# Expert tiles with plain scatters, a deeper TensorE pipeline, and a new order of work behind the last scan

## The diff under test

The sums in HBM become one array with a row for every token-expert pair, so a scatter writes and adds nothing; the zeros and `x` are no longer put there. At the end the two rows of each token are loaded, added, and added to `x` in SBUF. Eight gathers lie ahead, and TensorE's gate and up products run two tiles ahead of the down products, in banks of their own (two for gate, three for up). In front, the second gating of the last scan goes ahead of the centering; shift and statistics of the first half of the tokens come between the output projection's two chunks; and the shared expert's products move ahead.

```diff
@@ mamba(), behind the last scan
-        roots = [self.ln_root(self.X, 0, TB, added)]
+        for t in range(TB):
+            self.ve_ln_stat(self.X, t)
         tail.product()
         tail.add()
         gated = tail.gate_second()
-        for t in range(TB):
-            self.ve_center(t, 1, 3)
         gated += tail.gate_first()
         out = self.pe_out(NL - 1, 1, gated, self.s_hs.at())
-        added += [self.ve_out(self.X, c, out[c]) for c in (2, 3)]
-        roots.append(self.ln_root(self.X, TB, NT, added[2:]))
-        shifted = [self.ve_shift(self.N, t, 1, 3, roots[0]) for t in range(TB)]
-        self.norm_root, self.x_root = self.ln_root(self.N, 0, TB, shifted[-1:]), roots[1]
+        self.ve_ln_aggr(0, TB)
+        root = self.po_ln_root(0, TB)
+        for t in range(TB):
+            self.ve_center(t, 1, 3)
+        shifted = [self.ve_shift(self.N, t, 1, 3, root) for t in range(TB)]
+        added.append(self.ve_out(self.X, 2, out[2]))
+        self.norm_root = self.ln_root(self.N, 0, TB, shifted[-1:])
+        added.append(self.ve_out(self.X, 3, out[3]))
+        self.x_root = self.ln_root(self.X, TB, NT, added[2:])
+        self.ve_neg_mean(0, TB, self.norm_root)
@@ experts(), the order of routing and shared expert
-            turn(0)
-            pe_logits(0, logits[0])
-            turn(1)
-            pe_logits(1, logits[0])
+            for c in (0, 1):
+                turn(c)
+            for c in (0, 1):
+                pe_logits(c, logits[0])
+            ac_silu_table()
+            for c in (0, 1):
+                pe_shared_up(c, 0, gates[c])
+                pe_shared_up(c, 1, ups[c])
...
             for c in (2, 3):
                 turn(c)
+            for c in (2, 3):
                 pe_logits(c, logits[1])
+            for c in (0, 1):
+                ve_shared_clip(c, gates[c])
+                ac_shared_silu(c, gates[c].left)
+            ve_top(0, logits[0])
+            for c in (0, 1):
+                ve_shared_hidden(c, ups[c])
             ve_top(1, logits[1])
             masks = ve_masks()
+            ac_second()
...
+            for c in (0, 1):
+                pe_shared_down(c, banks[c])
@@ the tiles
-            NG = 6
+            NG = 8
...
-                po.indirect_dma_start(sum_dram[j % 2], bass.IndirectOffsetOnAxis(dst[:, j:j + 1], 0), yo[j % NY][:], None,
-                                      compute_op=ALU.add).then_inc(*y_put[j % 2].up(16))
+                po.indirect_dma_start(y_dram, bass.IndirectOffsetOnAxis(dst[:, j:j + 1], 0), yo[j % NY][:], None).then_inc(
+                    *y_put[j % NY].up(16))
...
             for j in range(NTILE):
-                if j + 2 < NTILE:
-                    pe_tile_turn(j + 2)
-                    ve_tile_turn(j + 2)
-                if j + 3 < NTILE:
-                    ac_weights(j + 3)
-                if j + 1 < NTILE:
-                    pe_up(j + 1)
-                    ve_clip(j + 1)
-                    ac_silu(j + 1)
-                if j + 2 < NTILE:
+                if j + 3 < NTILE:
+                    pe_tile_turn(j + 3)
+                    ve_tile_turn(j + 3)
+                    ac_weights(j + 3)
+                if j + 2 < NTILE:
+                    pe_up(j + 2)
+                    ve_clip(j + 2)
+                    ac_silu(j + 2)
                     ve_weights_down(j + 2)
@@ the end
-                engine.dma_start(to[:, 4 * c:4 * c + 4, :].rearrange("p k d -> p (k d)"),
-                                 sum_dram[k][c * CH:(c + 1) * CH].rearrange("(p k) d -> p (k d)", p=P)).then_inc(
-                                     *y_in[c].up(16))
+                lo = i * TOK + c * CH
+                engine.dma_start(to[:, 4 * c:4 * c + 4, :],
+                                 y_dram[lo:lo + CH].rearrange("(k p) d -> p k d", p=P)).then_inc(*y_in[c].up(16))
...
-                ve.tensor_tensor(x, x, more, ALU.add).then_inc(*self.mod_v.up())
+                ve.tensor_tensor(y, y, more, ALU.add).then_inc(*mixed.up())
+                ve.wait_ge(*mixed.at())
+                ve.tensor_tensor(x, x, y, ALU.add).then_inc(*mixed.up())
```

More of the change, by code:

```diff
@@ L1466, in mamba @@
         added = [self.ve_out(self.X, c, tail.out[c]) for c in (0, 1)]
-        roots = [self.ln_root(self.X, 0, TB, added)]
+        for m in added:
+            ve.wait_ge(*m)
+        for t in range(TB):
+            self.ve_ln_stat(self.X, t)
         tail.product()
@@ L2503, in experts @@
             idf = sb("top_index_f", [P, NT, 8])
+            spare = sb("spare", [P, NT])
             e2, wt = sb("exp_second", [P, NT]), sb("weights", [P, 2 * NT])
@@ L2519, in experts @@
             src, dst = sb("row_from", [P, NTILE], U32), sb("row_to", [P, NTILE], U32)
-            other = sb("second_choice", [P, NTILE])
+            got = sb("moe_rows", [P, NT, D])
             shg, shu = sb("shared_gate", [P, TOK])[:], sb("shared_up", [P, TOK])[:]
-            NG = 6
+            NG = 8
             xg = [sb(f"tile_rows{s}", [P, 2 * D + 1]) for s in range(NG)]
@@ L2531, in experts @@
             n_dram = self.n_dram
[L2532 to L2539, removed]
+            y_dram = nc.dram_tensor("moe_out_rows", (2 * TOK + NTILE * P, D), F32, kind="Internal").ap()
+            (w_in, n_put, fixed, route, exp2, sh_silu, x_mm, x_out, w_copy, d_copy, up_mm, clip, gate,
+             hid, dn_mm, y_out, mixed, shared_gated) = (self.sig(n) for n in (
+                "experts_in", "normed_put", "route_const", "route", "exp_second_done", "shared_silu",
+                "x_mm", "x_out", "gate_up_copy", "down_copy", "gate_up_mm", "clipped", "gate_silu",
+                "hidden", "down_mm", "y_out", "mixed", "shared_gated"))
+            y_put = [self.sig(f"y_put{s}") for s in range(NY)]
             y_in = [self.sig(f"y_in{c}") for c in range(NC)]
@@ L2559, in po_constants @@
                     *fixed.up())
-                po.iota(trash[:], [[P, NTILE]], base=TOK + P, channel_multiplier=1,
+                po.iota(trash[:], [[P, NTILE]], base=2 * TOK + P, channel_multiplier=1,
                         allow_small_or_imprecise_dtypes=True).then_inc(*fixed.up())
@@ L2565, in po_constants @@
                 po.memset(first[:, :, 0:1], 0.0).then_inc(*fixed.up())
[L2566 to L2572, removed]
             def po_gate_shared():
@@ L2646, in ve_masks, with ac_silu_table @@
                 return route.at()
+            def ac_silu_table():
+                ac.activation(spare[:], self.half[:], ACT.Silu)
             def ac_second():
@@ L2655, in ve_weights @@
                 ve.wait_ge(*exp2.at())
[L2656 to L2660, removed]
+                ve.tensor_scalar(w2, e2[:], 1.0, None, ALU.add).then_inc(*route.up())
+                ve.wait_ge(*route.at())
+                ve.reciprocal(w1, w2).then_inc(*route.up())
+                ve.wait_ge(*route.at())
+                ve.tensor_tensor(w2, e2[:], w1, ALU.mult).then_inc(*route.up())
             def sp_weights():
-                sp.wait_ge(*weigh.at())
+                sp.wait_ge(*route.at())
                 for i in range(2):
@@ L2767, in ve_rows @@
                 ve.tensor_tensor(empty[:], empty[:], trash[:], ALU.mult).then_inc(*route.up())
-                ve.tensor_scalar(other[:], row[:], float(P + TOK), -float(TOK), ALU.is_ge, ALU.mult).then_inc(*route.up())
                 ve.wait_ge(*route.at())
-                ve.scalar_tensor_tensor(out=row[:], in0=row[:], scalar=-float(P), in1=other[:], op0=ALU.add,
+                ve.scalar_tensor_tensor(out=dst[:], in0=row[:], scalar=-float(P), in1=empty[:], op0=ALU.add,
                                         op1=ALU.add).then_inc(*route.up())
-                ve.wait_ge(*route.at())
-                ve.tensor_tensor(dst[:], row[:], empty[:], ALU.add).then_inc(*route.up())
                 return rows_from, route.at()
@@ L2781, in pe_shared_up @@
                           start=True, stop=True).then_inc(bank.full[0], 1)
[L2783 to L2790, removed]
             def ac_shared_silu(c, clipped):
@@ L2818, in pe_shared_down @@
                 mm.then_inc(bank.full[0], 1)
[L2820 to L2823, removed]
             def turn(c):
@@ L2832, in experts @@
             logits = [ring.take(b) for b in range(NB)]
-            gates, ups = {c: ring.take(2 + c) for c in (0, 1)}, {}
-            self.ve_neg_mean(0, TB, self.norm_root)
+            gates = {c: ring.take(i) for c, i in ((0, 2), (1, 3))}
+            ups = {c: ring.take(i) for c, i in ((0, 5), (1, 6))}
             apply_norm(range(TB), self.norm_root, range(4))
@@ L2838, in experts @@
             po_gate_shared()
-            sp_put_zeros()
             shifted = [self.ve_shift(self.N, t, 1, 3, self.x_root) for t in range(TB, NT)]
             root = self.ln_root(self.N, TB, NT, shifted[-1:])
-            turn(0)
-            pe_logits(0, logits[0])
-            turn(1)
-            pe_logits(1, logits[0])
+            for c in (0, 1):
```

(125 more changed lines are left out.)

## What the kernel has to compute

```python
h = _layernorm(x) * (1 + ca) + sa
x = x + ga * scan_block(h)                     # two blocks; the last output projection ends here
h = _layernorm(x) * (1 + cb) + sb
# mixture of experts: E = 8 experts, K = 2 of them for each token, F = 512, and a shared one, FS = 128
n = _layernorm(h) * ln_gamma + ln_beta
logits = n @ router_w                          # 2048 x 8
top, which = top_2(logits); w = softmax(top)
def _swiglu(x, gu_w, dn_w):
    gate, up = jnp.split(x @ gu_w, 2, axis=-1)
    return jax.nn.silu(jnp.clip(gate, -10.0, 10.0)) * up @ dn_w
moe = sum_k w[k] * _swiglu(n, gate_up_w[which[k]], down_w[which[k]]) + _swiglu(n, shared_gate_up_w, shared_down_w)
x = x + gb * moe
```

## Baseline

| what | value |
|---|---|
| median of 3 runs | 1141.19 us (1139.79 to 1141.57) |
| profiled execution, its time | 1141.29 us |
| its span in the trace | 1140.0 us |
| TensorE, VectorE, ScalarE, GpSimd busy | 91%, 85%, 71%, 47% of the span |
| last scan's last step, by the chain | 927.6 us |
| first gate and up products, by the chain | 1002.5 us |
| GpSimd busy, 1025 to 1065 us | 32.38 of 40 us |
| TensorE busy, 1025 to 1065 us | 35.91 of 40 us |
| granted clock, 960 to 975, 975 to 1002, 1025 to 1065 us | 0.50, 0.71, 1.00 |
| last gather's data, last scatter's issue, last addition, by the chain | 1107.4, 1124.4, 1135.8 us |

### Profiler output for the unedited kernel

The page is one execution under the profiler, slowest core; times in us unless marked ns, Lnnn a source line. Parts: engine busy times, 40 slices in busy tenths (PEclk is TensorE's granted clock), DMA queues, the critical chain, the costliest instruction groups (busy, mean ns, idle before and its releaser), DMA issues. The chain is left out here.

```text
span 1140.0 us, 21250 instructions
## 1 busy us (share of the span) xinstructions
PE 1033.4 (91%) x7771; PEld 643.7 (56%) x7771; DVE 970.8 (85%) x1319; ACT 808.3 (71%) x1576; POOL 538.9 (47%) x485
## 2 busy tenths in 40 slices
PE   6899999999999887989999999899999984699984
PEld 4222222222222343468898984478898964398884
DVE  6899999999995776979999996989999996777774
ACT  3279898999999545978888845898888922255551
POOL 5400431010101121037989981049999972258884
PEclk9779999999999798799999999899999995699997
DMA  5210100000004520108999970128999967443335
GB/s 159 69 44 15 30 16 17 28 22 25 16 2 76 130 56 3 58 16 194 249 244 220 227 182 3 58 56 195 233 251 224 235 139 256 82 91 64 64 64 137
DMA packets 65608, 121.17 MB, mean 106 GB/s; under 512 B 15598, under 2 KB 33902, under 8 KB 65504
## 3 DMA queue, kind: packets, MB, share of 16 engines
q0 software_dynamic: 19872, 52.79, 24.9%
q1 hardware_dynamic: 43928, 64.82, 18.3%
q10 hardware_dynamic: 1704, 2.20, 0.6%
HBM read 58.02 MB, written 13.32 MB: 63 GB/s over the span
## 5 line engine op out<-in xcount | busy, mean ns | idle before, releaser
L2260 PEld LDWEIGHTS m_pair<-filter_w,delta_x_t 128*128 128x128 f32 x2560 | 294.0, 192 | 42.4 <-issue 42.4
L2260 PE MATMUL m_pair<-filter_w,delta_x_t 128*128 128x112 f32 (+3 forms) x2560 | 298.6, 276 | 9.0 <-DVE h_t L2287 3.5
L570 DVE TENSOR_REDUCE neg_max<-max_ps 128x1 f32<-128x1024 f32 x256 | 293.3, 1213 | 10.9 <-PE max_ps L559 10.8
L686 ACT ACTIVATE exp_scores<-score_k 128x512 f32<-128x512 f32 x512 | 273.9, 599 | 20.7 <-PE score_k L678 13.4
L2236 ACT ACTIVATE decay<-delta,a_log 128x1024 f32<-128x1024 f32 x128 | 145.7, 1142 | 49.3 <-DVE normed L2287 28.7
L559 PE MATMUL max_ps<-k_rows,q_rows 48*128 48x512 bf16 x512 | 166.7, 404 | 7.7 <-DVE neg_max L570 6.5
L2228 ACT ACTIVATE filter_w<-filter,b_t 128x112 f32<-128x112 f32 (+1 forms) x576 | 167.4, 374 | 0.0
L706 PE MATMUL score_k<-exp_scores,v_cols 128*32 128x256 f32 x2048 | 165.2, 396 | 0.0
L678 PE MATMUL score_k<-q_rows,k_rows 51*128 51x512 bf16 x512 | 162.8, 390 | 0.6 <-DMA q_rows<-neg_max_rows 0.6
L579 POOL CAST neg_max_parts<-neg_max 128x16 bf16<-128x16 f32 x16 | 3.1, 196 | 228.9 <-DVE neg_max L570 228.9
L559 PEld LDWEIGHTS max_ps<-k_rows,q_rows 48*128 48x128 bf16 x512 | 30.1, 95 | 120.7 <-DVE neg_max L570 92.7
(11 more groups left out here) (316 smaller groups left out, 1616.0 us busy)
## 6 DMA issues: line engine op xcount, KB each, us to landing
c_row<-c_rows SPq DMA_DIRECT2D x64, 512.0 KB, 6.2
x_inner<-normed POOLq DMA_DIRECT2D x16, 512.0 KB, 6.6
delta_x<-mod_memory POOLq DMA_DIRECT2D x15, 512.0 KB, 8.2
delta_x<-x_inner POOLq DMA_DIRECT2D x15, 512.0 KB, 8.2
x_inner<-h_t POOLq DMA_DIRECT2D x14, 512.0 KB, 6.0
mod_memory<-h_t POOLq DMA_DIRECT2D x14, 512.0 KB, 9.3
mod_memory<-normed POOLq DMA_DIRECT2D x12, 512.0 KB, 8.8
gate_up_all<-in_gate_up_w SPq DMA_DIRECT2D x8, 512.0 KB, 7.5
```

Of the source, the lines that this page charges most:

```text
L570: ve.tensor_reduce(nm[leg % 2][:, 4 * j + qt:4 * j + qt + 1], mps[:, bank:bank + 2, :].rearrange("p a q -> p (a q)"), AX_X, ALU.max, negat ...
L686: ac.activation(pt[a % 4][:, HEADS[r % 4], :], eps[:, bank, :], ACT.Exp, scale=SC).then_inc(*exped.up())
L2260: mm = pe.matmul(vps[blk][:, lo:hi], self.duT[b][:, c, blk * P:(blk + 1) * P], wf[g % 3][:, lo:hi], start=True, stop=True)
```

## Expected

Behind the last scan it saw a dependent chain, then 39 tiles bound by GpSimd at 3.18 us each. 1141.2 - 10 (tiles) - 5 (front) + 1.5 (end) = 1127.7 us; it predicted 1128.5 us, 1120 to 1137.

## On the chip

Change in run time: -1.6%.

The changed kernel took 1121.32 us (median of 6 runs, 1120.14 to 1127.7), the kernel before 1140.87 us beside it (6 runs, 1137.65 to 1143.38). The ratio is 0.9839 with a 95% interval of 0.9812 to 0.9866, so the kernel is 15 to 21 us faster. The profiled execution took 1122.62 us, its span is 1121.0 us.

What follows compares the result with a forecast made beforehand.

Steps and rivals of the forecast that it cites:

- the mechanism: 39 expert tiles: without the addition GpSimd falls from 3.18 to about 2.58 us a tile and TensorE becomes the bound.
- tiles: 39 expert tiles: TensorE's 2.79 us replaces GpSimd's 3.18 us a tile, 15 us less, counted as -10 us.
- front: Last scan to first tile: VectorE work in the projection wait, two shared down products out of the chain; -5 us.
- the end: After the tiles: two additions a chunk instead of one, 0.68 us more for the last, and 512-byte rows; +1.5 us.
- The scatter as the bound of the tiles: Tiles: without its addition a scatter costs GpSimd 0.99 us instead of 1.59, leaving TensorE to bind at 2.79 us.
- the charge for the deeper pipeline: Start of the tiles: one more up product is needed ahead of the first down product, 1.79 us.
- the cut: Tiles: gain lowered from 15 to 10 us for first and last tiles not at GpSimd's pace and the deeper pipeline.
- that case: Tiles: scatter stays 1.59 us without the addition; two more gathers ahead give 2.6 us, near 1135 us; chance about 0.3.
- VectorE's step: Front: first half's shift and statistics fill VectorE's 6.54 us projection wait; logits can come about 8 us earlier.
- the price of the shared products: Front: four shared products on TensorE before the second half's turns, at a low clock, reduce 8 us to 5.
- The routing's new order: Front, on TensorE: turns and router products in pairs, shared products between; within the -5 us, without a separate size.
- its term for the short rows: End: final loads in rows of 512 bytes instead of longer ones, part of the +1.5 us.

## Afterwards

### Why the prediction was right in sum and wrong in its parts

The forecast was 1128.5 us (1120 to 1137) and the kernel took 1121.32 us: the direction and the mechanism held, the size was 7 us short, just within the range. The terms add up to 1127.7 us; no term gives the other 0.8 us. Two gains were forecast too small (tiles by 2.7 us, front by 4.4 us), and only the end, by 1.2 us, missed the other way. That the time still lies 1.3 us inside the range owes something to luck. There are two main causes. First, a scatter without an addition takes GpSimd 0.99 us instead of 1.59, so that TensorE's 2.79 us a tile and no longer GpSimd's 3.18 us sets the pace of the 39 tiles: with this alone changed in the old kernel the tiles took 110.7 instead of 123.9 us and the kernel 1127.1 us, beside 1141.6 us for the old one. Second, VectorE's order behind the last scan brings the first gather 8.7 us nearer: with only this part put back as it was, the first gather came 66.9 us after the last scan, as in the old kernel, instead of 58.3 us, and the changed kernel took 1128.4 us.

**The scatter as the bound of the tiles.** It was forecast that a gather's 0.99 us is what a scatter costs without the addition, and that TensorE then binds at 2.79 us a tile. Both came out to the hundredth. With the addition put back into the changed kernel the pair took 3.19 us again and the kernel 1131.5 us. The Trainium skill ("DMA: Bandwidth & Descriptors", section "SWDGE vs HWDGE vs iDMA") says that a transfer issued from GpSimd has its descriptors computed by software on that engine. No run here shows that work by itself. What the traces show is that the addition brought 4368 more packets on the software queue, 112 a scatter, and 0.6 us more on GpSimd; whether the packets are what takes the 0.6 us is open.

**The size of that gain.** It was forecast as 10 us, after 39 x 0.39 = 15 us had been cut for tiles that already ran faster and for one more up product (1.79 us) ahead of the first down product. It measured 12.7 us. The failed step is the charge for the deeper pipeline: TensorE idled only 0.15 us from the first up product to the last finished tile, so the up product done early was one less to do later. With one tile of lead the tiles took 112.1 us, with two 111.2 us. What was left of the cut, 3.4 us for the first and last tiles, was 0.9 us too much, as 15.2 - 12.7 = 2.5 us were lost in all. The second tile of lead is worth 0.9 us in the changed kernel, but the old loop with one tile and six gathers and a plain scatter took 110.7 us, so the deeper pipeline isn't what gives the gain. Where the scatters still add, it and the eight gathers are together worth at most 2.3 us (121.6 against 123.9 us); 2.6 us had been forecast for that case.

**The front.** It was forecast that VectorE's new order, which fills the time in which the output projection runs, could bring the router's results 8 us nearer, but that four shared products on TensorE, placed ahead of the second half's turns at a low clock, would take part of it back, leaving 5 us. The stretch from the last scan to the first up product went from 74.8 to 65.4 us, 9.4 us less. VectorE's step held: its wait was 6.1 us and not the projection's 6.54, and the first half's norm came 8.5 us nearer. The failed step is the price of the shared products, 3 us in the forecast. With them moved behind the router products, those ended only 0.9 us sooner after the start of the first half's last norm step (0.2 to 1.1 us against all kernels with the same order in front), and the first gather came 1.45 us later, because the shared products and what VectorE and ScalarE do with them then stood in the chain ahead of it.

The shared products take 5.6 us, but they run where TensorE would wait 2.4 us for the second half's norm, and in their course the granted clock rose from 0.50 to 1.00, that is from 1.2 to 2.4 GHz, after the router and shared products had kept TensorE busy; the turns and router products behind them then took 3.0 instead of 5.5 us. The Trainium skill ("TensorE: Matmul & The Clock Gate", section "Part 1: The HAM clock gate") says that the gate follows how busy the array has been; the trace agrees.

The rest of the front's gain, 0.75 us between the first gather and the first up product, lies where two shared down products leave the chain; no run took them alone.

**The routing's new order.** It was taken as a part of the front's gain. With the old order behind the scan and the new one in the routing, the first gather came 66.94 us after the last scan, as the 66.93 us of the kernel before. The pairing of turns and the shared products, taken together, give nothing until there; what each does alone in the old order is open.

**The end.** It was forecast at +1.5 us and measured +2.7. Plain scatters land sooner, which gives 0.9 us (13.7 to 12.8 us from the last scatter to the end when only the addition is taken out). The new ending costs 3.6 us on top: 2.6 us because the last transfers go in rows of 512 bytes (13.8 instead of 16.5 us with rows of 2 KB, the kernel at 1118.5 us), and 1.0 us for the rest with the second addition. The step was mis-sized in its term for the short rows, for which the forecast had 0.8 us (1.5 less 0.68 for the second addition).

### What to carry to other kernels

Add up each engine's fixed pieces for one turn of the loop, with the issue time ahead of each: here 3.18 us on GpSimd against 2.79 us on TensorE named the bound, and a busy share of 47% for the whole kernel hid it. A transfer that also adds is worth comparing with a plain one and an addition elsewhere; here the plain scatter won 13.2 us and its ending gave 3.6 back, most of it by the length of the rows. Work placed into a wait costs only what reaches beyond the wait. Independent products ahead of small ones can come with a higher clock for them: here 3.0 in place of 5.5 us.

### What the runs showed of the hardware that was not expected

- A gather of the same shape took GpSimd 1055 ns on average in the changed kernel and 971 ns with one tile of lead; the plain scatters took 985 and 984 ns. The lead alone isn't the reason, as the gather took 996 ns with two tiles of lead and the addition put back. In the two kernels with plain scatters GpSimd still waits for finished tiles, so it cost nothing visible. The cause is open.
- With the last loads, 1 MB on each of two queues, the core moved data at 245 GB/s in rows of 512 bytes (1107 to 1116 us) and at 311 GB/s in rows of 2 KB (1105.5 to 1113 us), stores beside them included; the first load to be waited for took 7.90 and 5.69 us.
- The unchanged part ahead of the last scan varied by 5.2 us between profiles (923.08 to 928.31 us), which is more than most terms of the sum. The granted clock goes along with such differences: four executions of the old kernel with plain scatters took 1121.1 us at a mean of 0.944, 1124.6 at 0.938, 1127.7 at 0.936 and 1127.0 at 0.932 (spans). Which sets which is open.
